# Second layer of a two-layer transformer kernel: another place for layer norms, head sums and output groups

**Profiler page.** The page is one execution under the profiler, slowest core; times in us unless marked ns, Lnnn a source line. Parts: engine busy times, 40 slices in busy tenths (PEclk is TensorE's granted clock), DMA queues, the critical chain, the costliest instruction groups (busy, mean ns, idle before and its releaser), DMA issues.

```text
span 856.3 us, 17842 instructions
## 1 busy us (share of the span) xinstructions
PE 811.2 (95%) x7076; PEld 278.9 (33%) x7076; DVE 751.6 (88%) x905; ACT 690.5 (81%) x1266; POOL 185.1 (22%) x196
## 2 busy tenths in 40 slices
PE   8969999999999999999999999999999999699997
PEld 5523442222222222222222222222222223255656
DVE  7938889999999999999999999999999923978986
ACT  4724449999999999999999999999999998465572
POOL 3514661000010010001001000100100011557675
PEclk9979999999999999999999999999999999889999
DMA  5164220222131231313124031321402011201001
GB/s 139 51 137 101 59 59 16 56 41 50 32 83 25 51 94 22 70 47 66 36 42 97 14 74 47 66 55 22 97 14 51 29 51 39 64 1 49 13 26 38
DMA packets 38012, 45.43 MB, mean 53 GB/s; under 512 B 14564, under 2 KB 27108, under 8 KB 36392
## 3 DMA queue, kind: packets, MB, share of 16 engines
q1 hardware_dynamic: 37064, 42.51, 21.3%
q10 hardware_dynamic: 864, 1.77, 0.7%
HBM read 26.15 MB, written 13.63 MB: 46 GB/s over the span
## 4 chain that ended last, share of the span: by engine, by line
PE 66%; DVE 22%; SPq 4%; ACT 3%; issue 2%; DMA 2%; POOL 1%; DVEq 0%; ACTq 0%; POOLq 0%
PE ps L1337 28%; PE ps L1323 25%; DVE negmax L979 12%; PE ps L1167 5%; PE ps L1300 3%; PE ps L1179 2%; SPq L404 1%; ACT probs L847 1%; PE ps L1427 1%; DVE probs L925 1%; ACT qa L814 1%; DVE arena L1076 1%; DMA q_far<-arena 1%; DVE tmp L894 1%; DVE arena L1095 1%
## 5 line engine op out<-in xcount | busy, mean ns | idle before, releaser
L979 DVE TENSOR_REDUCE negmax<-ps 128x1 f32<-128x1024 f32 x512 | 587.2, 1214 | 44.2 <-PE ps L1300 44.1
L847 ACT ACTIVATE probs<-ps 128x512 f32<-128x512 f32 x1024 | 549.5, 595 | 32.8 <-PE ps L1323 10.4
L1337 PE MATMUL ps<-probs,v_st 128*32 128x256 f32 x4096 | 327.0, 391 | 10.5 <-ACT probs L847 10.4
L1323 PE MATMUL ps<-qb,kb 50*128 50x512 bf16 x1024 | 310.8, 381 | 0.2
L1300 PE MATMUL ps<-ka,qa 48*128 48x512 bf16 x980 | 300.5, 382 | 6.7 <-DMA ka<-k_far 5.0
L1337 PEld LDWEIGHTS ps<-probs,v_st 128*32 128x32 f32 x4096 | 80.7, 108 | 225.4 <-ACT probs L847 215.1
L1323 PEld LDWEIGHTS ps<-qb,kb 50*128 50x128 bf16 x1024 | 63.3, 93 | 212.3 <-ACT probs L847 194.0
L342 POOL CAST nm_parts<-nm_turned 128x32 bf16<-128x32 f32 x30 | 6.9, 229 | 480.6 <-DVE nm_turned L988 480.6
L1167 PE MATMUL ps<-xnT,wT 128*128 128x512 f32 x192 | 98.0, 637 | 13.1 <-ACT arena L737 12.6
L633 POOL TENSOR_TENSOR arena<-arena 128x512 f32<-128x512 f32 x48 | 62.8, 1317 | 55.8 <-ACT arena L739 55.7
L1300 PEld LDWEIGHTS ps<-ka,qa 48*128 48x128 bf16 x980 | 57.7, 93 | 35.1 <-issue 17.1
(11 more groups left out here) (111 smaller groups left out, 459.3 us busy)
## 6 DMA issues: line engine op xcount, KB each, us to landing
qa<-q_near SPq DMA_DIRECT2D x16, 256.0 KB, 4.1
qb<-q_near SPq DMA_DIRECT2D x16, 256.0 KB, 4.3
v_st<-arena SPq DMA_DIRECT2D x16, 256.0 KB, 3.9
qb<-nm_parts SPq DMA_DIRECT2D x256, 1.0 KB, 1.7
c_scr<-ctx_raw SPq DMA_DIRECT2D x16, 256.0 KB, 2.0
xres<-_attn_hidden_states_dram SPq DMA_DIRECT2D x8, 256.0 KB, 7.0
q_near<-arena SPq DMA_DIRECT2D x32, 64.0 KB
q_far<-arena SPq DMA_DIRECT2D x32, 64.0 KB
```

What stands on the lines that cost most here:

```text
L847: nc.scalar.activation(probs[:, g % 2, k, :], ps[:, b_bank(g, k), :], ACT.Exp).then_inc(exp_done, 1)
L979: nc.vector.tensor_reduce(negmax[:, par, h // (HPG // 2), h % (HPG // 2), tt:tt + 1], ps[:, slot:slot + 2, :], AX.XY, ALU.max, negate=True ...
L1323: nc.tensor.matmul(ps[:, b_bank(g, k), :], kb[rows, par, kt * P:(kt + 1) * P], qb[rows, par, 4 * slot + k, :], start=True, stop=True).then ...
L1337: last = nc.tensor.matmul(ps[32 * q:32 * q + 32, 7, cols], v_st[:, par, kt, slot, :], probs[:, g % 2, q, cols], start=(u_g == 0 and half = ...
```

**Timings so far.**

| what | value |
| --- | --- |
| median of 3 runs (lowest to highest) | 859.55 us (858.69 to 860.2) |
| the profiled execution's own time | 858.23 us |
| its span | 856.3 us |
| TensorE busy (share of the span) | 811.2 us (95%) |
| VectorE busy | 751.6 us (88%) |
| ScalarE busy | 690.5 us (81%) |
| GpSimd busy | 185.1 us (22%) |
| mean granted TensorE clock | 0.984 |

**Computes.**

```python
B, T, D = 4, 1024, 128            # x: [4, 1024, 128] float32, HIDDEN = 384 in both layers
xn = _layernorm(x)
x = x + _L0_attn_ref(xn, ...) + _L0_ffn_ref(xn, ...)   # softmax attention, 16 heads of 8
xn = _layernorm(x)
x = x + _L1_attn_ref(xn, ...) + _L1_ffn_ref(xn, ...)   # linear attention, 64 heads of 2

def _L1_attn_ref(x, ...):
    q, k, v = heads(x @ Wq.T + bq), heads(x @ Wk.T + bk), heads(x @ Wv.T + bv)
    q, k = softmax(exp(beta) * q), softmax(exp(beta) * k)       # over the 2 channels of a head
    kv = jnp.cumsum(jnp.einsum('zsD,zsd->zsDd', k, v), axis=1)
    kn = jnp.cumsum(k, axis=1)
    num = jnp.einsum('zsD,zsDd->zsd', q, kv)
    den = jnp.sum(q * kn, axis=-1, keepdims=True)
    return merge_heads(num / den) @ Wo.T + bo

def _ffn(x, ...):
    return (silu(x @ wg.T) * (x @ wu.T)) @ wd.T                 # weights int32 / 127
```

**Modification.**

- The output projections of batches 0 and 1 run in the drain, at steps 19, 20 and 27, 28 of the last pair (before: batch 0 alone, at 24 and 26); the statistics of both and their normalisation are VectorE's there. Batch 1 is transposed in the second layer's first batch, and ScalarE copies it ahead of the silu table.
- The projection, residual add and statistics of batch b + 2 stand at the end of batch b. ScalarE normalises it at the start of the silu part of batch b + 1, and it is transposed between that batch's chunks.
- `pair_sums` stands after two gate blocks of chunk 0 and after four of chunk 1; the reciprocal (`invert`) is split from the multiplication (`divide`).
- `project(b, 0)` stands at the end of its own batch. The last output group runs in two halves, the first in the bank that held the ones of the running sums, and each half is added and stored by itself.
- The inversion of the last softmax sums stands after the first running sums, no longer ahead of the second layer. GpSimd's normalised context is written over its input, and its list is put in another order.

```diff
@@ -158,8 +158,8 @@
-        spare = carve(xnT, T)
-        ctx_in, rec_in, ctx_n = (spare(T)[0:P // HG].rearrange("p (u t) -> p u t", u=2) for _ in range(3))
+        spare = carve(xnT, 2 * T)
+        ctx_in, rec_in = (spare(T)[0:P // HG].rearrange("p (u t) -> p u t", u=2) for _ in range(2))
@@ -304,14 +304,28 @@
+        def parts(b, tc):
+            if (b, tc) == (B - 1, 1):
+                return slice(0, TPC // 2), slice(TPC // 2, TPC)
+            return (slice(0, TPC),)
+        def y_bank(part):
+            return ONES_BANK if part == slice(0, TPC // 2) else Y_BANK
+        def turn_bank(b, n):
+            return 3 if n == 0 else DEN_BANK if b == 1 else 2
@@ -477,6 +491,7 @@
...
                 sp.wait_ge(rsum_stored, 16 * (p + 1))
+                wait(sp, ctx_n_stored, 16 * p)
                 for dst, src in moves:
@@ -484,7 +499,7 @@
...
                 sp.wait_ge(ctx_n_ready, p + 1)
-                sp.dma_start(dst, ctx_n.rearrange("p u t -> p (u t)")).then_inc(ctx_n_stored, 16)
+                sp.dma_start(dst, ctx_in.rearrange("p u t -> p (u t)")).then_inc(ctx_n_stored, 16)
@@ -557,14 +572,14 @@
...
                     load_a(i + 1, 1)
+                if last:
+                    load_cn(0)
...
                 load_m(i, 1, 1)
-                if last:
-                    load_cn(0)
                 if not is_first(i):
@@ -577,23 +592,23 @@
...
                 address(sp, dst)
-                sp.wait_ge(x_added[1], 2 * b + tc + 1)
-                sp.dma_start(dst, result[:, tc, :, :]).then_inc(out_stored[tc], 16)
+                for part in parts(b, tc):
+                    sp.wait_ge(x_added[1], 2 * b + tc + 1 + part.start // 2)
+                    sp.dma_start(dst[:, part, :], result[:, tc, part, :]).then_inc(out_stored[tc], 16)
             load_cn(1)
+            load_cn(2)
             store_ctx(PAIRS - 1, 1)
...
             load_ctx(PAIRS - 1)
-            load_cn(2)
             store_ctx_n(PAIRS - 1)
+            load_cn(3)
             for b in range(B):
-                store(b, 0)
-                if b == 0:
-                    load_cn(3)
-                store(b, 1)
+                for tc in range(2):
+                    store(b, tc)
             for tc in range(2):
-                sp.wait_ge(out_stored[tc], 16 * B)
+                sp.wait_ge(out_stored[tc], 16 * (B + tc))
@@ -651,8 +666,7 @@
...
                 pool.wait_ge(ctx_loaded, 128 * (p + 1))
-                wait(pool, ctx_n_stored, 16 * p)
-                nc.gpsimd.tensor_tensor(ctx_n, ctx_in, rec_in, ALU.mult).then_inc(ctx_n_ready, 1)
+                nc.gpsimd.tensor_tensor(ctx_in, ctx_in, rec_in, ALU.mult).then_inc(ctx_n_ready, 1)
@@ -700,21 +714,21 @@
...
             def mix(b):
-                if b == 0:
-                    bias_x1(0)
+                if is_first(b):
+                    for n in range(2):
+                        bias_x1(n)
                 den_product(b, 0)
                 numerator(b, 0)
+                hidden(1, 2 * b, 0, silu1, up1, hid1, range(2))
+                den_product(b, 1)
+                hidden(1, 2 * b, 0, silu1, up1, hid1, range(2, BLK))
+                hidden(1, 2 * b + 1, 1, silu1, up1, hid1, range(1))
+                numerator(b, 1)
+                hidden(1, 2 * b + 1, 1, silu1, up1, hid1, range(1, BLK))
                 if is_first(b):
                     normalise(PAIRS - 1)
-                hidden(1, 2 * b, 0, silu1, up1, hid1)
-                if is_last(b):
-                    numerator(b, 1)
-                else:
-                    den_product(b, 1)
-                    bias_x1(b + 1)
-                hidden(1, 2 * b + 1, 1, silu1, up1, hid1)
-                if not is_last(b):
-                    numerator(b, 1)
+                if b + 2 < B:
+                    bias_x1(b + 2)
             batches(mix)
@@ -815,11 +829,9 @@
...
             def take_xnT1(b):
-                if b == 1:
-                    act.wait_ge(ctx_n_ready, PAIRS)
                 for n in range(2):
                     act.wait_ge(x1_turned, 2 * b + n + 1)
-                    nc.scalar.copy(xnT1(b, n), ps[:, 3 - n, :]).then_inc(xnT1_ready, 1)
+                    nc.scalar.copy(xnT1(b, n), ps[:, turn_bank(b, n), :]).then_inc(xnT1_ready, 1)
@@ -867,13 +879,15 @@
...
                     heads(b, tc)
+                if is_first(b):
+                    take_xnT1(1)
                 load_table(ACT.Silu)
+                if not is_first(b) and not is_last(b):
+                    normalise1(b + 1)
                 for at in range(2 * BLK):
-                    if at == BLK and not is_last(b):
-                        normalise1(b + 1)
-                    if at == 2 * BLK - 1 and not is_last(b):
+                    silu_and_up(1, 2 * BLK * b + at, at, silu1, up1)
+                    if at == BLK - 1 and not is_first(b) and not is_last(b):
                         take_xnT1(b + 1)
-                    silu_and_up(1, 2 * BLK * b + at, at, silu1, up1)
                 if not is_last(b):
@@ -1059,14 +1073,15 @@
-            def first_input():
+            def first_input(b):
...
                                             ALU.subtract, ALU.mult).then_inc(xn1_ready, 1)
+            def first_copies():
                 for n in range(2):
                     dve.wait_ge(x1_turned, n + 1)
-                    nc.vector.tensor_copy(xnT1(0, n), ps[:, 3 - n, :]).then_inc(xnT1_ready, 1)
+                    nc.vector.tensor_copy(xnT1(0, n), ps[:, turn_bank(0, n), :]).then_inc(xnT1_ready, 1)
@@ -1076,13 +1091,6 @@
-            def last_den():
-                c = 2 * B - 1
-                dve.wait_ge(scans, 3 * c + 1)
-                dve.wait_ge(den_done, c)
-                nc.vector.tensor_tensor(p3[:, 1, :], s_q[:, 1, :], c_k[:, 1, :], ALU.mult).then_inc(den_step, 1)
@@ -1094,13 +1102,14 @@
...
                                                  ALU.mult, ALU.add).then_inc(scans, 1)
-                    if n == 0 and c == 2 * B - 1:
-                        last_den()
-            def divide(b, tc):
+            def invert(b, tc):
                 c = 2 * b + tc
+            def divide(b, tc):
+                c = 2 * b + tc
                 dve.wait_ge(num_step, 3 * c + 3)
@@ -1110,17 +1119,25 @@
...
                 dve.wait_ge(x1_biased, 2 * b + 2)
-                dve.wait_ge(y_done[1], 2 * b + tc + 1)
-                nc.vector.tensor_tensor(result[:, tc, :, :], xres[:, ds(bt * b + TPC * tc, TPC), :],
-                                        ps[:, 7, :].rearrange("p (n d) -> p n d", d=D),
-                                        ALU.add).then_inc(x_added[1], 1)
+                for part in parts(b, tc):
+                    at = bt * b + TPC * tc
+                    dve.wait_ge(y_done[1], 2 * b + tc + 1 + part.start // 2)
+                    nc.vector.tensor_tensor(result[:, tc, part, :], xres[:, at + part.start:at + part.stop, :],
+                                            ps[:, y_bank(part), :].rearrange("p (n d) -> p n d", d=D)[:, part, :],
+                                            ALU.add).then_inc(x_added[1], 1)
...
             normalise(0)
-            first_input()
-            invert_sums(PAIRS - 1)
+            first_input(0)
+            first_copies()
+            for n in range(2):
+                add_proj(1, n)
+            statistics(1)
+            normalise(1)
+            dve.wait_ge(x1_turned, 2)
+            first_input(1)
@@ -1128,24 +1145,26 @@
...
                 if not is_first(b):
-                    divide(b - 1, 1)
-                if not is_last(b):
-                    add_proj(b + 1, 0)
+                    add_y1(0, b - 1)
                 products(b, 0)
                 running_sums(b, 0)
-                if not is_first(b):
-                    add_y1(0, b - 1)
+                if is_first(b):
+                    invert_sums(PAIRS - 1)
+                else:
+                    add_y1(1, b - 1)
                 products(b, 1)
-                if not is_last(b):
-                    add_proj(b + 1, 1)
-                    statistics(b + 1)
-                    normalise(b + 1)
                 running_sums(b, 1)
+                invert(b, 0)
                 divide(b, 0)
-                if not is_first(b):
-                    add_y1(1, b - 1)
+                if b + 2 < B:
+                    add_proj(b + 2, 0)
+                invert(b, 1)
+                divide(b, 1)
+                if b + 2 < B:
+                    add_proj(b + 2, 1)
+                    statistics(b + 2)
+                    normalise(b + 2)
             batches(mix)
-            divide(B - 1, 1)
             for tc in range(2):
@@ -1260,6 +1279,7 @@
...
                     pe.wait_ge(cn_loaded, 16 * (b + 1))
+                    pe.wait_ge(max_taken, ALL_A)
                     wait(pe, xnT1_ready, 2 * b)
@@ -1274,10 +1294,10 @@
...
                     pe.wait_ge(proj_added, 2 * b + 2)
-                else:
+                elif b != 1:
```

(75 more changed lines are left out.)

**Forecast.** TensorE was taken to bound the second layer's middle batches, and waits behind batch 1's norm the first. Terms in us: 6.2 + 1.4 + 4.7 - 2.3 = 10.0 less, or 849.5 us, range 843 to 856.

**Outcome.** The kernel now needs 1.6% less time.

The changed kernel takes 846.09 us (median of 4 runs, 844.75 to 847.51) against 859.88 us (median of 4 runs of the kernel before): a ratio of 0.9841 with a 95% interval of 0.982 to 0.9862, that is 13.8 us less (12 to 15.5). The forecast was 849.5 us, in a range of 843 to 856.

The account below looks back on a forecast made before the run.

Parts of the forecast that it names:

- First batch: Second layer's first batch: without batch 1's norm, 29 us instead of 35.2, so 6.2 us less.
- the reading that the norm is what holds this batch: First batch: TensorE waits behind batch 1's norm, which holds VectorE then ScalarE ahead of the silu; longest wait 4.10 us.
- 4 us of waiting for head and GpSimd together: First batch: waiting at its head and behind GpSimd, added to 25 us of matmuls to give 29 us.
- Middle batches: Second layer's middle two batches: 29.8 instead of 30.5 us each, 1.4 us less for both.
- TensorE's 28.4 us of work: Middle two batches: TensorE, the limit there at 28.4 of 30.5 us busy, keeps all that work.
- the forecast's counter-case, The strongest other side: Each second-layer batch: TensorE's fixed list waits for later VectorE or GpSimd sums; 3.5 us each gives 863 us; slower: 0.05.
- Last batch: Second layer's last batch, 36.8 us: 5.2 us of gains less 0.5 given back for GpSimd, so 4.7 us less.
- the output group that moves ahead: Last batch: one output group of 3.8 us moves ahead, out of this batch.
- The wait of 0.97 us between the last two groups: Last batch: this wait goes because the last group's first half has a bank of its own.
- The halves: End of the last batch: the last add and store are halved, about 0.4 us less.
- Drain: Drain ahead of the second layer: two more projections, each stopping ScalarE's exponentials 1.17 us, so about 2.3 us longer.

**Why the prediction was right, and where its sum was off.**

**What made the kernel faster.** In the second layer the time from the first query to the end fell from 133.0 to 118.9 us, at 2.2 us more in the drain ahead of it. TensorE's work there is nearly the same; its idle time fell by 7.9 us (18.4 to 10.5) and its busy time by 6.2 us, of which 2.1 us moved to the drain and the rest was time at the lower clock. The main cause is that waits in TensorE's fixed list went, above all those of the gates for ScalarE's silus: 10.9 us before (6.7 in the first batch, 2.1 in each of the two middle ones), 1.7 us after. No single place in the list is the cause: with the drain part alone (batch 1's norm in the drain) the kernel took 854.3 us, a ratio of 0.9944; with everything but batch 1's norm 850.65 us, a ratio of 0.9904; with both 846.09 us, 0.9841. The effects, 0.6% and 1.0%, about add up to the 1.6% of the whole.

**First batch: right in kind, too small.** The forecast had the first batch fall from 35.2 to 29 us because batch 1's norm leaves it. Measured: 27.4 us. But the norm's leaving alone gave 28.5 us without the output group that the changed batch also holds. The step that failed is the reading that the norm is what holds this batch. A second block stood beside it, GpSimd's product for the last context. The kernel before shows it already: of the two gate waits of the first batch only the second, 4.1 us, is behind the norm; the first, 2.6 us, is behind silus that waited 4.0 us for GpSimd (rows in the last section). With the norm gone, this product, 1.3 us of waiting for a transfer and 2.3 us of work ahead of the hidden products, kept the silus back 5.3 us and the gates 3.9. With the product moved to the batch's end as well, the first batch took 23.4 us. The changed kernel also puts it at the end. The forecast counted 4 us of waiting for head and GpSimd together; TensorE was idle 2.6 us.

**Middle batches: 1.4 us forecast, 2.6 us measured** (61.0 to 58.4), from two unlike halves. The forecast left TensorE's 28.4 us of work in both. That term was wrong for batch 2: each of the first three batches held the projection for the next one, and with one more batch's projection in the drain batch 2 holds none. The sum booked the added projections in the drain and not the 2.1 us that they free here. Batch 2 fell from 29.7 to 26.7 us, 1.8 us by TensorE's busy time and 1.2 us by its idle time. Batch 1 stayed, 31.4 to 31.8 us, and here the forecast's counter-case came true: VectorE runs batch 2's norm first and then the add that frees the bank of the output group, TensorE waits 2.9 us for it, and the group behind takes 1.5 us longer at the lower clock. The 31.4 us of before hold such a loss too, 1.7 us of low clock after a wait of 2.1 us, which batch 2 with the same wait did not have. With the add put ahead of the statistics, batch 1 took 28.9 us; the kernel's median was 843.3 us, by ratios (0.9832 and 0.9841) not clear of the noise.

**Last batch: 4.7 us forecast, 3.7 us measured** (36.75 to 33.05). Two terms of it: the output group that moves ahead was put at 3.8 us, and the batch's TensorE time fell by 3.4. The wait of 0.97 us between the last two groups was booked as a gain of the second bank. It is gone, but with the last group whole in its old bank it stays gone too, since the add is done 0.6 us before GpSimd's last product lets the group start; 1.4 us of waiting for that product stand there now. The halves bring 0.8 us, from add and store at the end.

**Drain: 2.3 us forecast, 2.2 us measured.** Each added projection held the exponentials for 1.17 us, as the two before had.

**The sum.** By these terms the profiled pair gained 7.8 + 2.6 + 3.7 - 2.2 = 11.9 us, less 1.3 us ahead of the drain, which gives the 10.6 us between the two spans. That is close to the forecast's 10.0 us in part because errors offset one another: the first batch and the middle ones gave 2.8 us more than forecast, the last 1.0 us less, and the 1.3 us is within the spread of executions. The medians differ by 13.8 us.

**The strongest other side did not come.** 3.5 us of new waits in each batch would have been needed; there was one of 2.9 us, beside one of 0.9 us for the add in batch 2 and one of 1.4 us for GpSimd in the last batch. Moving the output group to its own batch mattered least: with the groups back in the next batch the kernel took 847.23 us.

**What stays open.** Between the kernel with the drain part and the moved GpSimd product (853.16 us, 125.1 us from first query to end) and the changed kernel with late groups (847.23 us, 121.1 us) lie the norm one batch sooner, the head sums between the gates, the later inversion of the softmax sums, the halves (0.8 us) and GpSimd's other moves. The trace shows the norm's wait of 3.0 us in batch 1 in the first of them and not in the second, which waits 3.5 us there for VectorE's products instead; the head sums were not tried by themselves. Nor was the later inversion, though TensorE's wait at the head of the first batch fell from 3.0 to 0.9 us and was still 2.0 us with the drain part alone, which keeps the inversion in its old place.

**What to carry to other kernels.**

When a block that holds several engines is taken out of a stage, look in the same trace for what stands behind it in the other engines' lists: here one GpSimd product that waited for a transfer took back 5 us of the first batch until it went to the end of its list. Time that is won in one batch is not yet won in the kernel: one move shortened the first batch by 5.1 us, and the next batch gave 3.8 of them back. An add that frees a PSUM bank belongs ahead of a norm that nobody needs yet. And before two batches of one trace are compared, see whether a low clock followed a short wait in one of them: that alone was 1.7 us here.

**What the runs showed of the hardware.**

A short wait of TensorE could cost more than its length. In the changed kernel the granted clock was 0.98 in the stretch with the wait, up to 761.4 us, and 0.67 in the 4.6 us behind, so most of that time was at the lower of the two levels (1.2 GHz), and 24 matmuls took 4.33 us instead of 2.84. The windows of the kernel after:

```profile
754.20:761.40 7.20, 4.46 (x12) 1.72 (x10) 6.75 (x27) 5.84 (x9) 4.54 (x3) 0.98 0.30 73
761.40:766.00 4.60, 4.48 (x27) 4.51 (x28) 4.57 (x5) 4.29 (x10) 1.27 (x1) 0.67 0.33 113
766.00:786.00 20.00, 20.00 (x93) 12.28 (x92) 16.43 (x14) 9.57 (x16) 16.32 (x14) 1.00 0.05 14
```

The Trainium skill, page "TensorE: Matmul & The Clock Gate", section "Part 1: The HAM clock gate", says that the low rate is the default and that activity releases it. This trace agrees: the clock is back at 1.00 in the 20 us of dense matmuls that follow.

The cost did not come each time. In the kernel before, the gates waited 2.1 us for the silus in batch 1 and again in batch 2. The same four matmuls then took 3.67 us (granted clock 0.54 from 782.9 to 786.6 us) and 1.98 us (1.00 from 814.3 to 817.0 us). With the drain part alone, where both batches have the same order and the same waits, it was the other way round. These are the two waits of the kernel before, then the two with the drain part alone:

```profile
782.94 3.67 PE L1167 MATMUL ps<-xnT,wT 128*128 128x512 f32 x4 [2.12 <-ACT arena L737]
814.28 1.98 PE L1167 MATMUL ps<-xnT,wT 128*128 128x512 f32 x4 [2.10 <-ACT arena L737]
```
```profile
778.55 1.98 PE L1200 MATMUL ps<-xnT,wT 128*128 128x512 f32 x4 [2.12 <-ACT arena L752]
808.20 3.64 PE L1200 MATMUL ps<-xnT,wT 128*128 128x512 f32 x4 [2.10 <-ACT arena L752]
```

So the 1.7 us between batches 1 and 2 of the kernel before is clock and not order, and it fell to the one or the other by execution. Part of the spread between executions of one kernel may be this; only one execution of each was traced, so that is not shown.

VectorE stood still beside GpSimd. A VectorE product of two tensors in SBUF took 2.84 us beside a GpSimd product of 2.35 us, against 0.69 us in the median of its eight. Operations of VectorE on 8 columns, 0.17 us by themselves, took 3.52, 1.19 and 1.19 us in a row in the kernel before, while GpSimd multiplied. Here are the first two of them, GpSimd's work beside them, and the silu and the gates that waited for GpSimd's second product:

```profile
739.97 2.34 POOL L655 TENSOR_TENSOR xnT<-xnT 64x1024 f32<-64x1024 f32 x1 [0.90 <-DMA xnT<-r_scr]
740.03 3.52 DVE L896 SCALAR_TENSOR_TENSOR tmp<-tmp,vare 128x8 f32<-128x8 f32 x1
...
742.27 3.71 POOL L633 TENSOR_TENSOR arena<-arena 128x512 f32<-128x512 f32 x3
...
743.56 0.60 ACT L737 ACTIVATE arena<-ps 128x512 f32<-128x512 f32 x1 [3.99 <-POOL arena L633]
743.59 1.19 DVE L899 SCALAR_TENSOR_TENSOR rstd<-tmp,rstd 128x8 f32<-128x8 f32 x1
...
744.21 2.65 PE L1167 MATMUL ps<-xnT,wT 128*128 128x512 f32 x4 [2.59 <-ACT arena L737]
```

The Trainium skill, page "SBUF — State Buffer", section "SBUF: two separate sides", says that the two engines share a port pair which one instruction holds to its end while the other blocks, and that this holds for a VectorE operation with two inputs in SBUF beside a GpSimd one that reads SBUF. The rows agree: the VectorE operation at 740.03 us, which has two such inputs, ends at 743.55, about where GpSimd's first product behind the long one ends (three from 742.27 us on, 1.24 us each).
